# The shared expert's four later units stand one each in experts 6 to 9, instead of all four in expert 7

## The chip, the cores and the metric

The kernel runs on one core of one Trainium2 chip. Its time is the device time of one execution in microseconds (us). The engines are TensorE (PE; its weight loads stand apart as PEld), VectorE (DVE), ScalarE (ACT), GpSimd (POOL) and SyncE (SP), which here does nothing but issue transfers.

## The reference, cut to what matters

The whole computation is four blocks over 256 rows of 768 features, each a graph layer and a feed-forward layer. The change is in the feed-forward layer of the second block, where each of 16 experts picks its 32 best rows, and a shared expert of half an expert's width sees all 256:

```python
def _L1_ffn_ref(hidden_states, gate_weight, Wg, Wu, Wd, Ws_g, Ws_u, Ws_d):
    x = hidden_states.reshape(n, d)                      # n = 256, d = 768
    scores = jax.nn.sigmoid(x @ gate_weight.T)           # 16 experts
    capacity = math.ceil(n / E * TOP_K)                  # 32 rows an expert
    topk_score, topk_ids = jax.lax.top_k(scores.T, capacity)
    xg = x[topk_ids]
    gate = jax.nn.silu(jnp.einsum('ecd,efd->ecf', xg, Wg))    # 3072 wide
    up = jnp.einsum('ecd,efd->ecf', xg, Wu)
    out = jnp.einsum('ecf,edf->ecd', gate * up, Wd)
    out = out * topk_score[..., None]
    y = jnp.zeros((n, d), x.dtype).at[topk_ids.reshape(-1)].add(out.reshape(-1, d))
    shared = jax.nn.silu(x @ Ws_g.T) * (x @ Ws_u.T) @ Ws_d.T   # 1536 wide
    return y + shared
```

## The kernel before

All weights lie in device memory as 288 units of 128 x 4608 floats, 2304 KB each, in the order in which they are used. They pass through a ring of four slots in SBUF (`ring`, `RING = 4`). SP goes through the units in order (L361): it waits until the slot's last user has counted `slot{s}_used` up and then issues the unit's transfer, which counts `slot{s}_full` up when it has landed. So never more than four units are held or under way, and a unit can be issued only when the unit four places ahead of it has been used up.

In the second block's feed-forward layer an expert has 24 tiles of 128 of its 3072 columns, taken in 6 groups (`GROUPS`) of 4 tiles. A group needs two units: 48 products for gate and up (L885), 24 on each unit, the Silu on ACT (L1351), its product with up on DVE (L1666), a transposition on PE (L890), a copy on ACT (L1353), and 16 products with the down weights (L896). Both slots are given back at the end of L896. At the end of an expert DVE copies its result (L1673), and PE adds it to the 256 rows with 8 products (L924, `y1_ready`); then it turns the next expert's scores (L905), which ACT copies to `pwe` (L1348).

The shared expert has 12 tiles in 6 units of two tiles. Two units are worked off ahead of the experts, while the rows are being ranked. The other four (`SH_UNITS`) stand between groups of an expert. Such a unit has 48 products of the full height and 256 columns for gate and up (`sh_gu`, L826), a Silu (L1344) and a product (L1629) for each of its two tiles, and 16 products of 384 columns for down (`sh_down`, L836); its slot is given back at their end. It uses the same PSUM banks 0 and 1 as the groups, and bank 1 also holds what is copied to `pwe`, hence its wait for `pwe_ready`.

Counts of products are those of the trace, where each product of the program's order stands as two.

The order is written out by hand. On PE the experts run in pairs (`experts1`): a loop over the pairs 0 to 2 (L929), the pair of experts 6 and 7 written out with `mixed`, and a loop over the pairs 4 to 7 (L932). ACT and DVE have a loop over experts 0 to 6, expert 7 (`MIX`) written out, and a loop over experts 8 to 15. `pair_unit` and `shared_unit` say which unit of the weights is whose; the host lays the weights out by the same functions.

## Time and profile before

| | us |
|---|---|
| median of three runs | 2760.07 (2759.48 to 2764.86) |
| the profiled execution | 2766.64, its span 2765.1, granted clock 0.888 |
| PE busy | 2176.6 (79% of the span) |
| PEld busy | 1294.6 (47%) |
| DVE, ACT, POOL busy | 523.3 (19%), 532.6 (19%), 289.1 (10%) |
| L885, the experts' gate and up | 373.8 busy, idle ahead of it 281.4, of which 278.0 for the ring's transfers |
| L896, the experts' down | 188.7 busy |
| transfers | 686.22 MB, 248 GB/s over the span |

The experts take the time from about 820 to 1950 us. Expert 7 runs from 1286 to 1392. The profile's lines give an instruction by its line in the kernel, its engine, its operation, what it writes and reads, and how often it stands there. A granted clock of 1.00 is TensorE's 2.4 GHz, 0.50 its lower level of 1.2 GHz; means over a stretch lie between. "issue" is a wait for which the profile shows no releaser.

### The profile page before, as it was taken

The page shows a single profiled execution, that of the slowest core. Times are in us where ns is not written, and L with a number is a line of the kernel's source. Part 1 is how long each engine was busy: PE and PEld are TensorE (multiplying, and loading weights), DVE is VectorE, ACT ScalarE, POOL GpSimd, SP SyncE. Part 2 cuts the span into 40 slices and gives each one's busy share as a digit, 9 for nine tenths or more (in the row PEclk, how much of TensorE's full clock was granted, in tenths as well). Part 3 has the DMA queues.
Part 4 walks back from the last instruction along what each step waited for, and adds up shares of the span by engine and source line. Part 5 has one row for each costly group of instructions (what it writes and reads, how often), then busy time and mean ns, then how long its engine had stood idle before and what let it go on. Part 6 is the DMA issues. An engine that isn't in the chain of part 4 may idle for free.

```text
span 2765.1 us, 34121 instructions
## 1 busy us (share of the span) xinstructions
PE 2176.6 (79%) x14544; PEld 1294.6 (47%) x14544; DVE 523.3 (19%) x875; ACT 532.6 (19%) x935; POOL 289.1 (10%) x382
## 2 busy tenths in 40 slices
PE   9999999997685655666955665656669999999967
PEld 5843575345562222223622222222456777777743
DVE  6047402762640000000000000000520000000021
ACT  1079414961310000000000000000211111111100
POOL 1147402740100000000000000000100000000000
PEclk9999999998797787878988778787769999999979
DMA  6510022002029999999899999999303777777713
GB/s 183 154 69 1 35 103 103 1 1 103 1 81 420 427 420 416 419 426 397 332 421 417 411 425 386 424 396 422 128 35 143 293 284 288 290 281 294 286 62 148
DMA packets 80314, 686.22 MB, mean 248 GB/s; under 512 B 42953, under 2 KB 42953, under 8 KB 43346
## 3 DMA queue, kind: packets, MB, share of 16 engines
q1 hardware_dynamic: 80210, 684.67, 61.7%
q8 instruction: 86, 1.41, 0.2%
q14 instruction: 18, 0.15, 0.0%
HBM read 683.86 MB, written 0.79 MB: 248 GB/s over the span
## 4 chain that ended last, share of the span: by engine, by line
PE 54%; DMA 26%; ACT 9%; DVE 6%; issue 5%; SPq 1%; POOL 0%; DVEq 0%; POOLq 0%; ACTq 0%
DMA ring<-in_weights 26%; PE ps L1069 9%; PE ps L1047 9%; PE ps L518 7%; PE ps L885 5%; ACT ps L1269 5%; PE ps L896 4%; PE ps L826 2%; PE ps L653 2%; ACT gate_in L1244 2%; PE ps L667 1%; PE ps L633 1%; PE ps L530 1%; PE ps L562 1%; PE ps L836 1%
## 5 line engine op out<-in xcount | busy, mean ns | idle before, releaser
L885 PE MATMUL ps<-ring,scratch 128*32 128x256 f32 x4608 | 373.8, 473 | 281.4 <-DMA ring<-in_weights 278.0
L885 PEld LDWEIGHTS ps<-ring,scratch 128*32 128x32 f32 x4608 | 161.3, 132 | 492.6 <-DMA ring<-in_weights 348.4
L1069 PEld LDWEIGHTS ps<-scratch,ring 128*128 128x128 f32 x2304 | 286.1, 192 | 50.1 <-issue 1.6
L1069 PE MATMUL ps<-scratch,ring 128*128 (+1 forms) x2304 | 286.9, 275 | 0.8 <-issue 0.8
L1047 PE MATMUL ps<-ring,scratch 128*128 128x384 f32 x768 | 278.2, 486 | 0.0
L1543 DVE TENSOR_TENSOR scratch<-ps,qTs 128x1024 f32<-128x1024 f32 x192 | 231.2, 1223 | 204.8 <-ACT ps L1269 202.8
L896 PE MATMUL ps<-ring,scratch 128*32 128x384 f32 x1536 | 188.7, 621 | 35.2 <-ACT scratch L1353 35.2
L1666 DVE TENSOR_TENSOR scratch<-scratch,ps 128x128 f32<-128x128 f32 x96 | 27.6, 288 | 977.4 <-ACT scratch L1351 977.4
L1269 ACT ACTIVATE ps<-ps,bgr 128x1024 f32<-128x1024 f32 x192 | 204.8, 1083 | 30.4 <-PE ps L653 28.8
L653 PE MATMUL ps<-sel,gate_in 64*128 64x512 f32 x768 | 199.4, 624 | 10.8 <-DVE scratch L1543 9.8
L1351 ACT ACTIVATE scratch<-ps 128x128 f32<-128x128 f32 x96 | 26.6, 277 | 817.0 <-PE ps L885 817.0
L1047 PEld LDWEIGHTS ps<-ring,scratch 128*128 128x128 f32 x768 | 131.9, 191 | 52.9
L1404 ACT ACTIVATE scratch<-ps,sm 128x128 f32<-128x128 f32 x192 | 70.5, 367 | 435.2 <-PE ps L1069 435.2
L436 POOL TENSOR_TENSOR scratch<-scratch 128x512 f32<-128x512 f32 x96 | 121.7, 1268 | 301.1 <-DVE scratch L1543 294.8
L416 POOL TENSOR_TENSOR gate_in<-gate_in,mask 32x256 f32<-32x256 f32 x192 | 113.4, 606 | 61.3 <-ACT gate_in L1218 53.3
L653 PEld LDWEIGHTS ps<-sel,gate_in 64*128 64x128 f32 x768 | 62.8, 185 | 109.4 <-DVE scratch L1543 68.4
L463 POOL COPY scratch<-scratch 128x192 f32 (+1 forms) x16 | 5.5, 346 | 1027.4 <-DVE scratch L1673 971.2
L667 PE MATMUL ps<-scratch,stack 128*32 128x256 f32 x1152 | 101.5, 387 | 4.5 <-DVE scratch L1543 2.9
L1769 DVE COPY scratch<-ps 128x384 f32<-128x384 f32 x8 | 4.5, 558 | 515.2 <-PE ps L1047 515.2
L896 PEld LDWEIGHTS ps<-ring,scratch 128*32 128x32 f32 x1536 | 46.2, 126 | 111.6 <-ACT scratch L1353 57.2
L518 PE MATMUL ps<-scratch,ring 128*128 128x256 f32 x432 | 93.8, 379 | 1.4 <-ACT scratch L1232 1.4
L890 PE MATMUL ps<-ident,scratch 128*128 128x128 f32 x96 | 36.8, 383 | 68.8 <-DVE scratch L1666 68.8
(257 smaller groups left out, 1947.1 us busy)
## 6 DMA issues: line engine op xcount, KB each, us to landing
ring<-in_weights SPq DMA_DIRECT2D x288, 2304.0 KB, 10.6
qTs<-in_qT SPq DMA_DIRECT2D x32, 96.0 KB, 3.1
x<-in_x SPq DMA_DIRECT2D x1, 768.0 KB, 4.7
out<-x SPq DMA_DIRECT2D x1, 768.0 KB, 3.3
sm<-in_small SPq DMA_DIRECT2D x1, 347.0 KB, 5.3
bgr<-in_small SPq DMA_DIRECT2D x16, 0.8 KB
scratch<-in_edges SPq DMA_DIRECT2D x1, 51.0 KB, 1.9
b2r<-in_rows SPq DMA_DIRECT2D x1, 24.0 KB
```

The costliest lines, as they stand in the source:

```text
L416: g.tensor_tensor(g_rows(k, h, 1 - q % 2, pr)[:, 2 * ap:2 * ap + 2, :, :], q_nat[pr, 2 * h + ap, fs].rearrange("p (j n) -> p j n", n=NB) . ...
L436: g.tensor_tensor(prod(c)[:, bs, 0:4, :], prod(c)[:, bs, 0:4, :], prod(c)[:, bs, 12:16, :], ALU.add).then_inc(sem("gate_add"), 1)
L518: last = mm(feat(bank)[:, n, :], w[:, k * D + n * P:k * D + (n + 1) * P], act[:, k, :], start=start and k == 0 and n % 2 == 0, stop=stop a ...
L653: last = mm(ps[:, pair_banks(g) + t, :], g_in[rows, k % 2, h, e, f], sel[rows, e, :, :], start=True, stop=True)
L667: last = mm(ps[t * NB:(t + 1) * NB, 2, (c % 2) * N:(c % 2 + 1) * N], stack[:, :], prod(c)[:, :, i, :], start=4 <= i < 8, stop=i < 4, skip_ ...
L885: last = mm(ps[32 * j:32 * j + 32, 0, 0:2 * P], xe[par][:, 3 * part + kk, :], ring[:, u % RING, b:b + 2 * P], start=part == 0 and kk == 0, ...
L896: last = mm(ps[32 * j:32 * j + 32, 2 + c, 0:HD], e_hT[:, 32 * j:32 * j + 32], ring[:, u % RING, b:b + HD], start=gi == 0, stop=gi == GROUP ...
L1047: last = mm(ps[:, 2 + c, 0:HD], mid2[F % 2], unit2(U)[:, b:b + HD], start=F == 0, stop=F == FT2 - 1)
L1069: last = mm(ps[:, F % 2, 0:CAP2], unit2(U)[:, b:b + P], xsel2[:, k, bass.ds(i * CAP2, CAP2)], start=k == 0, stop=k == KD - 1)
L1269: A(ps[:, b:b + 2, :], ps[:, b:b + 2, :], ACT.Sigmoid, bias=bgr[:, c % 4, c // 4:c // 4 + 1]).then_inc(sem("gate_sig"), 1)
L1404: A(mid2[F % 2], ps[:, F % 2, 0:CAP2], ACT.Relu, bias=S("fb1")[:, bass.ds(i * FT2 + F, 1)]).then_inc(sem("mid2" + t), 1)
L1543: tt(prod(c)[:, bs, :, :], ps[:, b:b + 2, :].rearrange("p a (i n) -> p a i n", n=NB), q_re[:, c % 4, c // 4, :].rearrange("p (b i) -> p b ...
```

## The change

`MIX` becomes 6, and `MIXED` is the range of experts 6 to 9. Each of these four has one shared unit behind its first group, where expert 7 had one behind each of its first four groups. On PE the pair of experts 8 and 9 is now written out as well, and the second loop covers pairs 5 to 7; on ACT and DVE experts 6 to 9 are written out, the first loop covers experts 0 to 5 and the second 10 to 15. The weights are laid out in the new order.

```diff
--- before.py
+++ after.py
@@ -49,8 +49,9 @@
 CAP3 = P // 2
 SH_FT = 12
 SH_EARLY = 4
-MIX = E1 // 2 - 1
 SH_UNITS = (SH_FT - SH_EARLY) // 2
+MIX = E1 // 2 - 2
+MIXED = range(MIX, MIX + SH_UNITS)
 UB = 36
 UW = UB * P
 RING = 4
@@ -81,12 +82,12 @@
 
 def pair_unit(e, g):
 
-    return U_E1 + 2 * (e * GROUPS + g) + (min(g, SH_UNITS) if e == MIX else SH_UNITS if e > MIX else 0)
+    return U_E1 + 2 * (e * GROUPS + g) + min(max(e - MIX + (g > 0), 0), SH_UNITS)
 
 
 def shared_unit(f):
 
-    return U_SH + f // 2 if f < SH_EARLY else pair_unit(MIX, (f - SH_EARLY) // 2) + 2
+    return U_SH + f // 2 if f < SH_EARLY else pair_unit(MIX + (f - SH_EARLY) // 2, 0) + 2
 
 
 
@@ -863,15 +864,16 @@
 
 
             BODY = 4 * GROUPS
-            assert BODY % RING == 0 and MIX % 2 == 1
+            assert BODY % RING == 0 and MIX % 2 == 0 and SH_UNITS % 2 == 0
 
 
 
             def experts1(i, after, mixed=False):
 
                 def pair_at(par, gi):
-                    return pair_unit(0, 0) + 2 * (par * GROUPS + gi) + after + \
-                        (min(gi, SH_UNITS) if mixed and par else 0)
+                    if mixed:
+                        return pair_unit(i * 2 + par, gi) - i * BODY
+                    return pair_unit(0, 0) + 2 * (par * GROUPS + gi) + after
 
                 def group(par, gi):
                     done = i * (2 * GROUPS) + (par * GROUPS + gi + 1)
@@ -908,9 +910,9 @@
                     last.then_inc(sem("pwe_turn"), 1)
                     for gi in range(GROUPS):
                         group(par, gi)
-                        if mixed and par and gi < SH_UNITS:
+                        if mixed and gi == 0:
                             pe.wait_ge(sem("pwe_ready"), e + 1)
-                            f = SH_EARLY + 2 * gi
+                            f = SH_EARLY + 2 * (e - MIX)
                             for q in range(2):
                                 sh_gu(f + q, 0)
                                 sh_gu(f + q, 1)
@@ -928,8 +930,9 @@
 
             with pe.Fori(0, MIX // 2) as i:
                 experts1(i, 0)
-            experts1(MIX // 2, 0, True)
-            with pe.Fori(MIX // 2 + 1, E1 // 2) as i:
+            for i in range(MIX // 2, (MIX + SH_UNITS) // 2):
+                experts1(i, 0, True)
+            with pe.Fori((MIX + SH_UNITS) // 2, E1 // 2) as i:
                 experts1(i, SH_UNITS)
 
             gat(1, 4)
@@ -1351,9 +1354,9 @@
                     A(e_silu, ps[:, 0, 0:P], ACT.Silu).then_inc(sem("e1_silu"), 1)
                     act.wait_ge(sem("e1_turn"), e * GROUPS + (gi + 1))
                     A(e_hT, ps[:, 1, 0:P], ACT.Copy).then_inc(sem("e1_hT"), 1)
-                    if mixed and gi < SH_UNITS:
-                        sh_silu(SH_EARLY + 2 * gi)
-                        sh_silu(SH_EARLY + 2 * gi + 1)
+                    if mixed and gi == 0:
+                        sh_silu(SH_EARLY + 2 * (e - MIX))
+                        sh_silu(SH_EARLY + 2 * (e - MIX) + 1)
 
             for f in range(SH_EARLY):
                 sh_silu(f)
@@ -1362,8 +1365,9 @@
                 A(xsel[:, k, :], ps[:, 2 + k % 2, :], ACT.Copy).then_inc(sem("xsel_even"), 1)
             with act.Fori(0, MIX) as i:
                 expert1(i)
-            expert1(MIX, True)
-            with act.Fori(MIX + 1, E1) as i:
+            for e in MIXED:
+                expert1(e, True)
+            with act.Fori(MIX + SH_UNITS, E1) as i:
                 expert1(i)
 
             gat(1, 4)
@@ -1664,9 +1668,9 @@
                     v.wait_ge(sem("e1_silu"), e * GROUPS + (gi + 1))
 
                     tt(e_h, e_silu, ps[:, 0, P:2 * P], ALU.mult).then_inc(sem("e1_act"), 1)
-                    if mixed and gi < SH_UNITS:
-                        sh_act(SH_EARLY + 2 * gi)
-                        sh_act(SH_EARLY + 2 * gi + 1)
+                    if mixed and gi == 0:
+                        sh_act(SH_EARLY + 2 * (e - MIX))
+                        sh_act(SH_EARLY + 2 * (e - MIX) + 1)
 
                 v.wait_ge(sem(f"slot{last_unit % RING}_used"),
                           e * (2 * GROUPS // RING) + (last_unit // RING + 1))
@@ -1674,9 +1678,10 @@
 
             with v.Fori(0, MIX) as i:
                 expert1(i, pair_unit(0, GROUPS - 1) + 1)
-            expert1(MIX, pair_unit(MIX, GROUPS - 1) + 1 - MIX * 2 * GROUPS, True)
-            with v.Fori(MIX + 1, E1) as i:
-                expert1(i, pair_unit(MIX + 1, GROUPS - 1) + 1 - (MIX + 1) * 2 * GROUPS)
+            for e in MIXED:
+                expert1(e, pair_unit(e, GROUPS - 1) + 1 - e * 2 * GROUPS, True)
+            with v.Fori(MIX + SH_UNITS, E1) as i:
+                expert1(i, pair_unit(E1 - 1, GROUPS - 1) + 1 - (E1 - 1) * 2 * GROUPS)
             v.wait_ge(sem("combined"), E1)
             residual()
 
```

PE before, in expert 7: from the first group's transposition over the first shared unit to the second group. Line 826 is the shared gate and up, 836 the shared down.

```order
L890 MATMUL ps<-ident,scratch 128x128 [waits e1_act]
L896 MATMUL ps<-ring,scratch 32x384 [waits e1_hT]
L896 MATMUL ps<-ring,scratch 32x384 x7
L826 MATMUL ps<-xT,ring 128x256 [waits slot0_full,pwe_ready]
L826 MATMUL ps<-xT,ring 128x256 x23
L836 MATMUL ps<-ring,scratch 128x384 [waits sh_act]
L836 MATMUL ps<-ring,scratch 128x384 x3
L836 MATMUL ps<-ring,scratch 128x384 [waits sh_act]
L836 MATMUL ps<-ring,scratch 128x384 x3
L885 MATMUL ps<-ring,scratch 32x256 [waits slot1_full]
L885 MATMUL ps<-ring,scratch 32x256 x11
```

And the part that follows at once, the second shared unit behind the second group:

```order
L890 MATMUL ps<-ident,scratch 128x128 [waits e1_act]
L896 MATMUL ps<-ring,scratch 32x384 [waits e1_hT]
L896 MATMUL ps<-ring,scratch 32x384 x7
L826 MATMUL ps<-xT,ring 128x256 [waits slot3_full,pwe_ready]
L826 MATMUL ps<-xT,ring 128x256 x23
L836 MATMUL ps<-ring,scratch 128x384 [waits sh_act]
L836 MATMUL ps<-ring,scratch 128x384 x3
L836 MATMUL ps<-ring,scratch 128x384 [waits sh_act]
L836 MATMUL ps<-ring,scratch 128x384 x3
```

PE now, in each of experts 6 to 9 (here expert 6), where L827 is the old L826, L837 the old L836, L887 the old L885:

```order
L892 MATMUL ps<-ident,scratch 128x128 [waits e1_act]
L898 MATMUL ps<-ring,scratch 32x384 [waits e1_hT]
L898 MATMUL ps<-ring,scratch 32x384 x7
L827 MATMUL ps<-xT,ring 128x256 [waits slot0_full,pwe_ready]
L827 MATMUL ps<-xT,ring 128x256 x23
L837 MATMUL ps<-ring,scratch 128x384 [waits sh_act]
L837 MATMUL ps<-ring,scratch 128x384 x3
L837 MATMUL ps<-ring,scratch 128x384 [waits sh_act]
L837 MATMUL ps<-ring,scratch 128x384 x3
L887 MATMUL ps<-ring,scratch 32x256 [waits slot1_full]
L887 MATMUL ps<-ring,scratch 32x256 x11
L887 MATMUL ps<-ring,scratch 32x256 [waits slot2_full]
```

The first shared unit stands as it did, behind L898 of the first group and ahead of the second group's L887. What moved are the other three: behind the second group's L898 now comes the third group, and the next shared unit stands six groups and a change of expert later.

ACT before, in expert 7, where L1344 is the shared Silu, L1351 and L1353 belong to a group:

```order
L1348 ACTIVATE scratch<-ps 128x256 [waits pwe_turn]
L1351 ACTIVATE scratch<-ps 128x128 [waits e1_gu]
L1353 ACTIVATE scratch<-ps 128x128 [waits e1_turn]
L1344 ACTIVATE scratch<-ps 128x256 [waits sh_act,sh_gu] x2
L1351 ACTIVATE scratch<-ps 128x128 [waits e1_gu]
L1353 ACTIVATE scratch<-ps 128x128 [waits e1_turn]
L1344 ACTIVATE scratch<-ps 128x256 [waits sh_act,sh_gu] x2
L1351 ACTIVATE scratch<-ps 128x128 [waits e1_gu]
L1353 ACTIVATE scratch<-ps 128x128 [waits e1_turn]
L1344 ACTIVATE scratch<-ps 128x256 [waits sh_act,sh_gu] x2
```

ACT now, in expert 6, where the shared Silu is L1347 and L1354 and L1356 belong to a group:

```order
L1351 ACTIVATE scratch<-ps 128x256 [waits pwe_turn]
L1354 ACTIVATE scratch<-ps 128x128 [waits e1_gu]
L1356 ACTIVATE scratch<-ps 128x128 [waits e1_turn]
L1347 ACTIVATE scratch<-ps 128x256 [waits sh_act,sh_gu] x2
L1354 ACTIVATE scratch<-ps 128x128 [waits e1_gu]
L1356 ACTIVATE scratch<-ps 128x128 [waits e1_turn]
L1354 ACTIVATE scratch<-ps 128x128 [waits e1_gu]
L1356 ACTIVATE scratch<-ps 128x128 [waits e1_turn]
L1354 ACTIVATE scratch<-ps 128x128 [waits e1_gu]
L1356 ACTIVATE scratch<-ps 128x128 [waits e1_turn]
```

Here too one pair of shared steps stands in an expert where there were four. DVE has the same order.

## Rows read from the trace of the kernel before

**Rows 1.** The page: the chain that ended last, by line

```profile
DMA ring<-in_weights 26%; PE ps L1069 9%; PE ps L1047 9%; PE ps L518 7%; PE ps L885 5%; ACT ps L1269 5%; PE ps L896 4%; PE ps L826 2%; PE ps L653 2%; ACT gate_in L1244 2%; PE ps L667 1%; PE ps L633 1%; PE ps L530 1%; PE ps L562 1%; PE ps L836 1%
```

**Rows 2.** Busy times by stretch: clock share, DMA share and GB/s stand last

```profile
core 0: us, PE busy (x) PEld busy (x) DVE busy (x) ACT busy (x) POOL busy (x), PEclk, DMA share, GB/s
1227.00:1295.00 68.00, 39.94 (x400) 15.46 (x399) 2.69 (x7) 3.71 (x13) 0.82 (x3) 0.82 1.01 424
1295.00:1363.00 68.00, 64.62 (x397) 45.37 (x398) 3.39 (x9) 3.96 (x12) 0.00 (x0) 0.97 0.82 333
1363.00:1431.00 68.00, 46.65 (x419) 23.75 (x421) 3.24 (x8) 3.92 (x13) 0.82 (x3) 0.90 0.94 391
```

**Rows 3.** The DMA view of 1218 to 1392: GB/s in 40 slices of 4.35 us

```profile
GB/s 415 458 406 424 453 390 419 436 432 415 424 436 427 373 436 436 419 436 424 428 364 8 364 406 428 419 64 339 398 432 386 81 385 403 420 369 68 385 407 441
```

**Rows 4.** Timeline of PE in expert 6: start, length, instruction, the wait before it

```profile
1266.53 2.79 PE L885 MATMUL ps<-ring,scratch 128*32 128x256 f32 x24 [3.98 <-DMA ring<-in_weights]
...
1270.88 2.79 PE L896 MATMUL ps<-ring,scratch 128*32 128x384 f32 x16 [0.37 <-ACT scratch L1353]
...
1277.52 1.50 PE L885 MATMUL ps<-ring,scratch 128*32 128x256 f32 x24 [1.47 <-DMA ring<-in_weights]
...
1280.43 1.50 PE L896 MATMUL ps<-ring,scratch 128*32 128x384 f32 x16 [0.37 <-ACT scratch L1353]
```

**Rows 5.** Timeline of PE in expert 7, its shared units

```profile
1295.12 12.29 PE L826 MATMUL ps<-xT,ring 128*128 128x256 f32 x48 [2.21 <-DMA ring<-in_weights]
...
1318.14 10.63 PE L826 MATMUL ps<-xT,ring 128*128 128x256 f32 x48
1328.60 5.32 PE L836 MATMUL ps<-ring,scratch 128*128 128x384 f32 x16
1333.85 2.80 PE L885 MATMUL ps<-ring,scratch 128*32 128x256 f32 x48
...
1339.49 10.63 PE L826 MATMUL ps<-xT,ring 128*128 128x256 f32 x48
```

**Rows 6.** An issue of SP, and the ring's landings of 1312 to 1383

```profile
1334.10 0.33 SPq L361 DMA_DIRECT2D ring<-in_weights  x1
...
DMA to landing us min/median/max: 9.1/9.9/15.1
```

**Rows 7.** Timeline of PE at the change into experts 5 and 6

```profile
1143.77 2.79 PE L885 MATMUL ps<-ring,scratch 128*32 128x256 f32 x24 [4.00 <-DMA ring<-in_weights]
...
1152.10 4.88 PE L924 MATMUL ps<-scratch 128*128 128x384 f32 x8 [1.20 <-DVE scratch L1673]
...
1157.13 2.80 PE L885 MATMUL ps<-ring,scratch 128*32 128x256 f32 x48
...
1210.40 2.37 PE L885 MATMUL ps<-ring,scratch 128*32 128x256 f32 x24 [3.99 <-DMA ring<-in_weights]
...
1221.27 2.80 PE L885 MATMUL ps<-ring,scratch 128*32 128x256 f32 x48
```

**Rows 8.** The branches of the two expert loops, and PE at 1670

```profile
L929 PEldq COMPARE_BRANCH  x3: 83/220/245, 948.8 to 1218.4; - x3
...
L932 PEldq COMPARE_BRANCH  x4: 79/3862/7623, 1530.9 to 1944.1; - x4
...
1670.61 0.68 PE L905 MATMUL ps<-ident,scratch 128*128 128x128 f32 x2 [5.25 <-issue]
1671.22 3.64 PE L885 MATMUL ps<-ring,scratch 128*32 128x256 f32 x32
1676.78 1.07 PE L885 MATMUL ps<-ring,scratch 128*32 128x256 f32 x16 [1.92 <-issue]
```

**Rows 9.** DMA views of 1392:1531 (first row) and 1663:1803, 40 slices of 3.5 us

```profile
q8 instruction: 6, 0.10, 0.3%
...
GB/s 425 400 427 400 84 74 358 448 437 421 421 432 395 432 427 421 421 427 432 453 427 432 415 427 437 421 427 415 427 432 437 353 442 421 410 432 448 406 432 427
...
q8 instruction: 9, 0.15, 0.5%
```

## The prediction

> **What bounds the kernel now.** I read the page first: the chain that ended last is spread over many lines, with 26% for the weight ring's transfers at its head [rows 1], so there are stretches with different limits. The table by stretches then places the change. Just ahead of expert 7 the ring's transfers run without a pause, 424 GB/s with PE busy for only 40 of 68 us [rows 2]. There the DMA is the bound, and a microsecond counts only if it stops the transfers. In the two stretches that hold expert 7 the rate falls to 333 and 391 GB/s while PE is busy for 64.6 of 68 us in the first: for that time PE is the bound. The third view shows how: between 1292 and 1379 us the row of rates has four holes, down to 8, 64, 81 and 68 GB/s, where its neighbours have 364 to 432 [rows 3]. Four holes, four shared units.
>
> **The pace of the ring.** In the undisturbed stretch PE resumes on the landings of two groups' second units at 1266.53 and 1277.52 [rows 4]: 10.99 us for the two units of a group, 5.5 us for a unit. A group needs less of PE: from the landing of its second unit to the end of its down product it takes 4.4 us with the fast clock (1277.52 to 1281.93) and up to 7.1 us with the slow one (1266.53 to 1273.67).
>
> **What the four units cost now.** From one shared unit's first product to the next are 21.35 us (1318.14 to 1339.49) [rows 5]: 10.46 for gate and up (L826), 5.25 for down (L836), 5.64 for the group between. In that time three units are taken up, which the ring could land in 3 x 5.5 = 16.5. So each costs 4.85 us of transfer time, and four cost 19.4. The stretches say the same: (424 - 333)/424 x 68 = 14.6 and (424 - 391)/424 x 68 = 5.3, together 19.9 us [rows 2]. I take 19.5.
>
> **What they cost one per expert.** The order of PE shows the place: the shared unit stands behind the first group's down product as before, but then five ordinary groups and the change of expert follow, and in these PE has time to spare. That spare time can't be saved up before: the ring has four slots, so what matters is one chain. Let the second unit of the first group land at 0. Its two slots come free at 4.4 to 7.1 and take the third and fourth transfer behind it; the shared unit lands at 5.5 and one more at 11. PE starts on the shared unit at 5.5, ends at 5.5 + 10.46 + 5.25 = 21.2, and SP issues the next load 0.25 later (product ends 1333.85, issue at 1334.10 [rows 5, 6]): 21.5. From issue to landing, when the queue is empty, are 9.1 us at the least and 9.9 in the middle of that stretch [rows 6]: it lands at 30.6 to 31.4. It is the fifth transfer behind 0, and without a pause would land at 27.5. The hole is thus 3.1 to 3.9 us; I take 3.5. The next group is then worked off at once (5.64 us), and its two loads are issued at 27.1, 3.5 us ahead of the landing before them. The same happens behind each shared unit now, and there is one hole per unit there [rows 3], so I expect no second one. Four times 3.5 is 14.
>
> The sum: 19.5 - 14 = 5.5 us gained; with the ends of the terms 19.9 - 12.4 = 7.5 and 19.4 - 15.6 = 3.8. The profiled execution took 2766.64 (span 2765.1 and 1.5 around it) and would take 2761.1. It lies 6.6 above the median of the runs shown, 2760.07, which would become **2754.5**.
>
> **What costs nothing.** The counts of products, of ACT's and DVE's shared steps and of loads are the same; SP's list is unchanged, only the weights lie in another order. A wait for `pwe_ready` stands ahead of the shared unit in four experts instead of one: ACT copies it at the expert's start, while the whole first group of PE (10 us with its waits for DMA) hides it; the copy is one of 128x256 elements, as long as a shared unit's Silu, and without that cover would cost well under 1 us. Behind it on PE stand the shared products, and behind those the groups. PE's code grows by one pair of experts written out; what that does to the fetching of code is the second rival below.
>
> **Bounds of the unknown.** The trace never shows a shared unit right behind a change of expert; the nearest rows are two changes. In the one into expert 5 the last group ran at the slow clock, the combining products L924 took 4.88 instead of 2.82, and the new expert's first products began at 1157.13, while their second unit, two paces after 1143.77, was due at 1154.8: 2.4 us late [rows 7]. I count the better: at the change into expert 6, where the new order begins, the last group's unit landed at 1210.40, so that the new one's second is due two paces later, at 1221.4, and PE starts at 1221.27 [rows 7]. The other price is the clock. The first shared unit began after 2.21 us of idleness and took 12.29 instead of 10.46 [rows 5]. So a cold start costs 1.8. Four times both would be 17, so a hole lies between 3.1 and 8.1 us; I take no surcharge, as behind the first group PE idles for only about a microsecond, and after idle times of 1.47 us it ran at its fast 1.50 [rows 4].
>
> **Rivals.**
>
> 1. *The holes only move.* Now one of four units starts cold. If all four do, because PE has waited before each, three more pay 1.8: 5.4, and the time is 2760. Two starts that are 2.4 late give the same. For it: the granted clock is 0.82 just ahead of expert 7 and 0.97 inside [rows 2], and waits of 4 us are followed by products that take 2.79 instead of 1.50 [rows 4]. Against: the wait ahead of the shared unit is about 1 us.
>
>    The Trainium skill, "TensorE: Matmul & The Clock Gate", section "HAM oscillation — how this bites in real kernels", speaks for this rival: work cut into portions with waits for data between them starts each portion at 1.2 GHz, where one long portion pays that once. The trace agrees for the groups, as the last two figures show.
>
> 2. *The jump back of the second loop.* The loop over experts 8 to 15 jumps back three times now; its branch took 7.6 us in the worst case, and PE then idled 5.25 us, and 1.92 more after another 2 + 32 products; in the loop over experts 0 to 5 the branch took 0.25 at most [rows 8]. In the second loop's first turn 6 packets of code were loaded, and in the third 9 [rows 9]: code that had been there was fetched again. Such a jump costs the ring some 6.4 us: in three slices of 3.5 us the rate is 84, 74 and 358 instead of 424 [rows 9]. After the change the loop has one turn less, and its code lies one written-out pair of experts further on: 800 products and 800 weight loads. If both remaining jumps find their code, 12.8 us go: 2742; if one does, 2748; if both miss, as two of three do now, nothing changes. Which it is depends on how the loop lies on the packets. 1,600 instructions in 6 to 7 packets make some 250 a packet. The second stall lies 2 + 32 pairs behind the jump, so a packet begins there, and the loop starts about 70 instructions ahead of one. Moved on by 1,600, which is six packets and 60 to 100 instructions, it starts close to a packet's edge: just ahead of it the loop touches eight packets, just behind it seven, like the loop that never missed. The present loop lost its code in two jumps of three, so I hold two misses for likelier, but the margin is a few instructions.
>
>    The Trainium skill, "Runtime: NRT & Kernel Launch", section "Instruction fetch mechanics", gives PE a first-in-first-out store of 2,048 instructions in blocks of 256, and says that a taken branch to what lies outside makes the engine wait for a fetch. By it the shifted loop starts a handful of instructions ahead of an edge, touches eight blocks and has a ninth fetched ahead, one too many: two misses, 2754.5. The packet counts of the present loop agree with such a store.
>
> 3. *Slower.* If all four shared units begin 2.4 us late, because the change of expert (L924 at the slow clock, then the first group) ends after the shared unit has landed, and cold as well, a hole is 3.5 + 2.4 + 1.8 = 7.7, four are 31 against 19.5 now: 2771. It decides from a delay of 1.4 us per unit (5.5/4); with 2.4 alone the four give 23.6 and 2764. For it: the change at 1152 [rows 7]. Against: it needs each expert to end with a slow group, and behind a shared unit the phase of fast and slow groups begins anew.
>
> **How the numbers follow.** The forecast has 0.50 (2751 to 2757.5), the first rival 0.20 (2758 to 2761), the second 0.17 (2742 or 2748), the slower one 0.13 (2764 to 2771). Within 0.2% (5.5 us, about what a measurement of this kernel can tell from no change) is 2754.6 to 2765.6, and the forecast lies on that edge: half of it and all of rival 2 are faster, 0.42; three quarters of rival 3 are slower, 0.10; the rest, 0.48, is the same. The range for 8 in 10 takes in the unknown prices, one jump that finds its code, and the lower end of rival 3: 2744 to 2764.
>
> **What would show it.** In the profile after, the row of rates has four single holes some 70 us apart, in experts 6 to 9, each about 0.6 of one of the present ones; no stretch of 68 us below 395 GB/s in experts 6 to 9. The next load is issued 16 us after the shared unit's first product. The first products L827 last 10.5 to 10.6 in each expert; 12.3 would be the cold start. The first product of a shared unit follows a wait of up to 1.1 us for DMA; no wait and a late start would be rival 1 or 3. The branch of the second loop (L935) has two jumps back of 7.6 us; 0.2 would be rival 2. The forecast is wrong if the holes are gone, if they are as deep as now, or if the difference arises outside experts 6 to 9.

## The result: 13 us slower, made by TensorE's code and not by the units' places

The changed kernel took 2767.19 us in the median of 20 runs (2757.84 to 2784.61), the kernel before, timed with it, 2754.44 (20 runs, 2740.96 to 2767.90). The ratio is 1.0048, 95% interval [1.0029, 1.0067]: slower by about 13 us, where 5.5 us faster was forecast. The time lies outside the range of 2744 to 2764.

The forecast had also set out from a median of three runs, 2760.07; over twenty it is 2754.44. Taken off that, the forecast gain of 5.5 us gives 2748.9, and the result lies 18 us above it.

The two profiled executions alone would mislead. The one of before took 2766.64, near the upper end of its own runs; the one of after took 2759.97 (span 2758.3), near the lower end of its own. The profile after, the page's chain by line; it answers to [rows 1]:

```profile
DMA ring<-in_weights 25%; PE ps L1072 9%; PE ps L1050 9%; PE ps L519 7%; PE ps L887 5%; ACT ps L1272 5%; PE ps L898 4%; PE ps L827 2%; PE ps L654 2%; ACT gate_in L1247 2%; PE ps L668 1%; PE ps L531 1%; PE ps L634 1%; PE ps L563 1%; PE ps L837 1%
```

Nothing stands out: the shares are those of before, with the ring at 25% in place of 26%. The stretches say more. Four that hold experts 6 to 9 of after, with the columns of [rows 2]:

```profile
1210.00:1280.00 70.00, 48.84 (x439) 25.63 (x439) 3.24 (x8) 3.92 (x13) 0.82 (x3) 0.93 0.97 404
1280.00:1355.00 75.00, 54.00 (x448) 27.77 (x452) 3.53 (x9) 4.47 (x15) 0.82 (x3) 0.84 0.96 396
1355.00:1430.00 75.00, 52.70 (x488) 27.21 (x476) 3.52 (x9) 4.47 (x15) 0.82 (x3) 0.90 0.97 407
1430.00:1505.00 75.00, 51.46 (x468) 26.83 (x464) 3.52 (x9) 4.47 (x15) 0.82 (x3) 0.91 0.98 411
```

The stretch at 333 GB/s is gone, and none is below 395, as the prediction asked. The DMA view of after from 1218 to 1392, GB/s in 40 slices of 4.35 us, beside [rows 3]:

```profile
GB/s 441 415 424 445 203 331 385 441 432 428 441 385 428 436 411 432 377 352 445 386 419 415 136 326 428 428 415 449 428 415 453 419 411 441 415 415 441 428 424 263
```

In place of four holes down to 8, 64, 81 and 68 within 90 us there are single ones some 76 us apart, here down to 203 and 136, and a third beginning at the end. Of the unit in expert 7, and of the first products of the one in expert 8, the timeline of PE in after shows (columns as in [rows 5]):

```profile
1299.23 1.50 PE L898 MATMUL ps<-ring,scratch 128*32 128x384 f32 x16 [0.37 <-ACT scratch L1356]
1300.66 10.63 PE L827 MATMUL ps<-xT,ring 128*128 128x256 f32 x48
1311.13 5.32 PE L837 MATMUL ps<-ring,scratch 128*128 128x384 f32 x16
...
1375.88 10.60 PE L827 MATMUL ps<-xT,ring 128*128 128x256 f32 x48 [1.22 <-DMA ring<-in_weights]
```

The unit starts warm (10.63, not 12.29) and is over 15.8 us after its first product, but no wait stands ahead of it: it is a little late. The other three of the four units had waited 0.88 to 1.22 us for their transfer. By the times at which the loads landed, experts 6 to 9 took 303.4 us from the last load of expert 5 to that of expert 9 (unit 89 to unit 141 of the ring's 288), and 312.0 in the profile of before. So in its own place the change gave 8.6 us in this pair of profiles. The loss must then be made elsewhere. The branches of the expert loops in after:

```profile
L931 PEldq COMPARE_BRANCH  x3: 83/220/240, 943.9 to 1212.7; - x3
L935 PEldq COMPARE_BRANCH  x3: 83/6357/7479, 1653.0 to 1940.3; - x3
```

and what PE did at the two jumps back of the second loop, its timeline in after around the changes into experts 12 and 14:

```profile
1652.78 2.82 PE L926 MATMUL ps<-scratch 128*128 128x384 f32 x8 [1.20 <-DVE scratch L1677]
1660.63 0.68 PE L907 MATMUL ps<-ident,scratch 128*128 128x128 f32 x2 [5.03 <-issue]
1666.54 4.29 PE L887 MATMUL ps<-ring,scratch 128*32 128x256 f32 x48 [5.23 <-issue]
...
1803.14 0.69 PE L907 MATMUL ps<-ident,scratch 128*128 128x128 f32 x2 [3.88 <-issue]
1809.04 4.72 PE L887 MATMUL ps<-ring,scratch 128*32 128x256 f32 x48 [5.21 <-issue]
```

Both jumps miss: the branch takes 6 to 7 us in place of 0.22, which is read as the code at its target being loaded again, as in [rows 8, 9]. Each costs two idle pieces, 5.03 + 5.23 and 3.88 + 5.21 us, where a miss of before cost 5.25 + 1.92 [rows 8], the other one 5.14 + 1.39. The ring sees it. The DMA view of after from 1645 to 1785, slices of 3.5 us:

```profile
GB/s 427 415 400 405 427 389 68 0 137 427 415 432 442 421 421 406 442 448 315 421 411 427 432 426 406 411 427 432 400 426 432 432 427 432 379 416 415 437 432 442
```

Three slices at 68, 0 and 137 where before had 84, 74 and 358 [rows 9]: at 424 GB/s that is 8.8 us of transfers lost against 6.2.

### The profile page after: what moved, and what is told of

Same layout as the page of the kernel before. It is cut to its first block, busy times and chain, and to the rows that moved or that the text cites. A ratio compares the mean times of both kernels' runs of the same rounds, so it can differ in the third digit from the quotient of the medians.

```text
span 2758.3 us, 34044 instructions
## 1 busy us (share of the span) xinstructions
PE 2169.0 (79%) x14544; PEld 1287.0 (47%) x14544; DVE 522.9 (19%) x875; ACT 532.7 (19%) x935; POOL 288.9 (10%) x382
## 4 chain that ended last, share of the span: by engine, by line
PE 54%; DMA 25%; ACT 9%; DVE 6%; issue 5%; SPq 1%; POOL 0%; DVEq 0%; POOLq 0%; ACTq 0%
DMA ring<-in_weights 25%; PE ps L1072 9%; PE ps L1050 9%; PE ps L519 7%; PE ps L887 5%; ACT ps L1272 5%; PE ps L898 4%; PE ps L827 2%; PE ps L654 2%; ACT gate_in L1247 2%; PE ps L668 1%; PE ps L531 1%; PE ps L634 1%; PE ps L563 1%; PE ps L837 1%
## 5 line engine op out<-in xcount | busy, mean ns | idle before, releaser
L887 PE MATMUL ps<-ring,scratch 128*32 128x256 f32 x4608 | 373.0, 473 | 283.7 <-DMA ring<-in_weights 273.1
L887 PEld LDWEIGHTS ps<-ring,scratch 128*32 128x32 f32 x4608 | 161.7, 131 | 496.0 <-DMA ring<-in_weights 346.9
L898 PE MATMUL ps<-ring,scratch 128*32 128x384 f32 x1536 | 190.2, 625 | 35.2 <-ACT scratch L1356 35.2
L1354 ACT ACTIVATE scratch<-ps 128x128 f32<-128x128 f32 x96 | 26.6, 277 | 821.9 <-PE ps L887 821.9
L898 PEld LDWEIGHTS ps<-ring,scratch 128*32 128x32 f32 x1536 | 46.4, 127 | 112.2 <-ACT scratch L1356 57.2
```

Source lines behind the costliest of these rows:

```text
L887: last = mm(ps[32 * j:32 * j + 32, 0, 0:2 * P], xe[par][:, 3 * part + kk, :], ring[:, u % RING, b:b + 2 * P], start=part == 0 and kk == 0, ...
L898: last = mm(ps[32 * j:32 * j + 32, 2 + c, 0:HD], e_hT[:, 32 * j:32 * j + 32], ring[:, u % RING, b:b + HD], start=gi == 0, stop=gi == GROUP ...
```

## The experiments

The engine's instructions are loaded in packets of a fixed size. Theory A: the loss is made at the second expert loop's jumps back, because its code now begins just ahead of a packet's edge. Its rival, theory B: the units' new places cost it. There are 16 runs; a median is one of 12 executions (once 10, once 6) where it has a ratio beside it, and a single time otherwise. Between executions of one kernel the time has a standard deviation of 5 to 11 us (4 in the one timed six times), so a difference of two kernels timed together is known to about 6 us. Some pairs were timed on different chips, where the mean of the kernel before was 2751.6 to 2758.9; the text says so where it matters. Two figures are used throughout, both from the landing times of the ring's loads in each trace: the time of experts 6 to 9 as above, and the time that experts 12 and 14 took beyond the pace of 5.49 us a unit, from 10.99 for two [rows 4] (the jumps back lie at their beginning), which was 19.0 us in after and 14.0 in before.

Where the edges of code packets lie is worked out thus. The instruction queue q8 moved 6 packets in 0.10 MB and 9 in 0.15 [rows 9], 16 KB each. The second stall of before at 1676.78, behind 2 + 32 pairs of weight load and product [rows 8], fixes one edge. In after it stands behind 2 pairs (1666.54), so the edge is 64 instructions nearer, while the loop moved on by 1,600: the other 1,536 are six packets, an estimate of 256 instructions for each. The other edges lie at multiples of 256 from the first. In the compiled programs the second loop's first instruction stands 72 ahead of an edge before the change (its last 17 instructions reach into an eighth packet), and 5 ahead of one after it (83 reach into the eighth). These counts were made in the compiled programs; of them the profile rows show only behind how many products the second stall comes.

### The changed kernel again, and the loop's place alone

**The changed kernel once more:**

> The changed kernel once more, as the measure for the other three. Theory A (code): the 13 us are made at the two jumps back of TensorE's second expert loop, at the change from expert 11 to 12 and from 13 to 14; in the profiled execution TensorE waited there 5.03 + 5.23 us and 3.88 + 5.21 us in 'issue'. Theory B (place): the units in their new place cost it, in experts 6 to 9. Both: about 1.005 times before (some 2767 us beside 2754), and in the profile both jumps miss again, with about 10 us each of idle time in two pieces.

Measured: 2768.58 us, 1.0052 [1.0026, 1.0077]; experts 12 and 14 took 21.1 us over the pace. The loss repeats, and so do both misses:

```profile
L935 PEldq COMPARE_BRANCH  x3: 83/5966/6642, 1654.6 to 1939.4; - x3
```

**12 instructions ahead of the loop:**

```diff
+            for _ in range(24):
+                pe.wait_ge(sem("onehot1_ready"), 1)
             with pe.Fori((MIX + SH_UNITS) // 2, E1 // 2) as i:
                 experts1(i, SH_UNITS)
```

> The changed kernel with 24 waits on a semaphore that has long been reached, which come out as 12 instructions, ahead of TensorE's second expert loop. The order of all work is unchanged; only the instructions of the loop stand 12 further on, so that its first one, which stood 5 ahead of the edge of a code packet of 256, stands 7 behind one, and the loop touches 7 packets in place of 8. Theory A (code): both jumps back come at once (the branch at the second loop's end shows 0.2 us for all three), and the time falls by the price of two misses, 13 to 20 us: 0.993 to 0.998 times before, 2735 to 2750 us. Theory B (place): as the changed kernel, 1.005 times before, 2767 us; the branches' times may change but the span doesn't.

Measured: 2752.85 us, 0.9997 [0.9972, 1.0022]. The branch of the second loop in this kernel:

```profile
L937 PEldq COMPARE_BRANCH  x3: 83/215/217, 1673.4 to 1940.7; - x3
```

No jump misses, and 15.7 us are gone against the same kernel with the loop 12 instructions earlier, on the same chip. That is within the 13 to 20 us expected as the price of two misses; the time itself lies above the 2735 to 2750 named with it. The order of the work is the same in both. Experts 12 and 14 took 2.4 us over the pace in place of 21.1. As the explanation of the loss theory B falls: it is made by where the loop stands in its code packets.

### The kernel before, with the loop moved

**78 instructions** (the same edit with 156 waits ahead of `with pe.Fori(MIX // 2 + 1, E1 // 2)`) and **66 instructions** (132 waits):

> The kernel before with 156 waits that come out as 78 instructions ahead of TensorE's second expert loop: its first instruction stands 7 behind a packet's edge, 7 packets are touched, and none of its jumps back should miss. The 78 waits cost at most some 3 us once, ahead of expert 10. Theory A: 0 to 10 us faster than before (before's own median already holds some hits), 0.996 to 1.000; the branch at the loop's end shows 0.2 us for all three. Theory B: no difference from before within 3 us, since the loops' jumps don't matter.

> The kernel before with 132 waits that come out as 66 instructions at the same place: the loop's first instruction stands 5 ahead of a packet's edge, as in the changed kernel, and 8 packets are touched. Against the kernel with 78 it has 12 instructions less and the loop in another place of its packets. Theory A: two or three jumps back miss, each with two idle pieces on TensorE of about 5 us, and the time is 15 to 25 us above that with 78 (and 10 to 20 us above before: 1.003 to 1.007). Theory B: the same as the one with 78, within 3 us, as before.

Measured: 2754.47 us with 78, 0.9992 [0.9967, 1.0016]; 2781.83 with 66, 1.0108 [1.0074, 1.0141] (6 runs). Twelve waits fewer make it 27.4 us slower. The branch with 78:

```profile
L934 PEldq COMPARE_BRANCH  x4: 76/215/217, 1528.8 to 1937.2; - x4
```

The branch with 66:

```profile
L934 PEldq COMPARE_BRANCH  x4: 83/6360/6955, 1524.4 to 1956.0; - x4
```

and, with 66, PE at the change into expert 12:

```profile
1673.63 0.69 PE L905 MATMUL ps<-ident,scratch 128*128 128x128 f32 x2 [3.95 <-issue]
1680.31 4.36 PE L885 MATMUL ps<-ring,scratch 128*32 128x256 f32 x48 [5.99 <-issue]
```

All three jumps miss, with the pair of pieces that after has (3.72 to 4.43 and 5.38 to 5.99 us): 27.4 / 3 = 9.1 us of the whole time each, a little above the 15.7 / 2 = 7.9 of after. The kernel before, untouched in its order of work, is made slower than the changed one by the loop's place alone. Against the expectation the size was above its 15 to 25.

**20 instructions** (40 waits), for the size of a miss and its chance:

> The kernel before with 40 waits, 20 instructions, ahead of the second expert loop. Its first instruction then stands 52 ahead of a packet's edge (in the kernel before 72, in the one with 66 instructions 5), and its last 37 instructions reach into the eighth packet (before: 17, missing at 2, 0 and 1 of the three jumps in three profiles). If it is a race between the jump and the fetch that the last edge sets off, twice the reach gives more misses: two or three in the profile, each of one long idle piece of about 5 us and a short one below 2 us, since the next edge is far, some 7 us of ring each in place of 9: 2765 to 2776, 1.004 to 1.008. If misses depend on something else than the reach, it stays at before's 2755 with 0 to 1 misses.

Measured: 2771.22 us, 1.0045 [1.0018, 1.0072]. The branch of this kernel, and under it its timeline of PE at the change into expert 10:

```profile
L934 PEldq COMPARE_BRANCH  x4: 76/5911/6295, 1523.0 to 1943.0; - x4
```

```profile
1529.16 0.68 PE L905 MATMUL ps<-ident,scratch 128*128 128x128 f32 x2 [3.51 <-issue]
1529.77 2.75 PE L885 MATMUL ps<-ring,scratch 128*32 128x256 f32 x22
1534.68 2.54 PE L885 MATMUL ps<-ring,scratch 128*32 128x256 f32 x26 [2.16 <-issue]
```

All three jumps miss now. The second piece comes behind 22 products, where before had it behind 32 [rows 8]. 20 instructions are ten pairs of weight load and product, so the edge stands just where it should; that confirms that 40 waits moved the loop by 20 instructions. The second piece is shorter (2.16, and 3.37 and 3.09 at the other two jumps) than the 4.9 to 6.0 at an edge some 5 instructions behind. That fits a next packet which is on its way while the rest of the first is run, though no row shows the fetch itself. Over the kernel with 78 it is 16.8 us, 5.6 a jump, where 7 was expected; the two were timed on different chips.

### Is a miss of the kernel before chance?

> The kernel before, unchanged, for one more profile. In the profile that the prediction was read from, two of the three long jumps back of TensorE's second expert loop missed (branches 79/3862/7623), yet the kernel with 78 instructions ahead of the loop, in whose profile none misses (76/215/217), has the same median, 2754.5 beside 2754.6. Theory A: the misses of before are chance, since only its last 17 instructions reach into the eighth packet, and most executions have none or one; then this profile shows three jumps of 0.2 us, or one that misses, and a time of 2741 to 2757. Theory B: before always misses two, and the 78 instructions cost as much (14 us) as two misses; then this profile shows 79/3862/7623 again.

> The same once more, since one profile can't tell chance from rule. Theory A: not the same number of misses in all three profiles of before. Theory B: two misses each time, of experts 12 and 14.

Measured: 2752.4 and 2769.86 us, one run each. The second loop's branch in the first:

```profile
L932 PEldq COMPARE_BRANCH  x4: 83/215/221, 1525.4 to 1930.7; - x4
```

and in the second:

```profile
L932 PEldq COMPARE_BRANCH  x4: 83/218/8171, 1530.7 to 1948.0; - x4
```

With the profile that the prediction was read from (79/3862/7623 [rows 8]) these are two, none and one misses in three executions of one program: it is chance, and theory A holds here too. With 17 instructions in the eighth packet it missed 2, 0 and 1 times of three; with 37, in one profile, three of three. A race between the jump and the fetch at the last edge would do this; it is a reading and not shown.

### The loop written out, before and after

```diff
-            with pe.Fori(MIX // 2 + 1, E1 // 2) as i:
+            for i in range(MIX // 2 + 1, E1 // 2):
                 experts1(i, SH_UNITS)
```

and the same for the changed kernel's loop.

> The kernel before with TensorE's second expert loop written out six times, so that nothing there jumps back. Theory A: as the one with 78 instructions ahead of the loop, within 4 us: 2748 to 2756, 0.997 to 1.001 times before. If before's median holds misses or the 78 instructions cost something, it comes out up to 8 us below it (0.997). Against: code that is never reused has to be read once per pass, 10 us for each 256 instructions here, beside 5 us that one packet took at a miss; if that falls behind anywhere, it is slower than before.

> The changed kernel with the same loop written out. Against the one above it differs by the units' places alone. The profiles so far give experts 6 to 9 some 9 us less in the changed kernels (landing of the last unit of expert 5 to that of expert 9: 305 us in the mean of three, 314 in three of before). Theory A with the forecast's own sum: 5 to 9 us faster than the written-out before, 2742 to 2748, 0.996 times before. Theory B (the place gives nothing or costs): the same as the written-out before within 3 us, or slower by up to 13, 2750 to 2768. The two padded kernels stood at -1.6 us with an uncertainty of about 5.

Measured: 2754.7 us, 0.9995 [0.9968, 1.0023], and 2752.64, 0.9982 [0.9956, 1.0008]. Without any jump the changed order is 2.1 us faster in the medians; the difference of the means is -2.3 with an uncertainty of 5.8. That is short of the 2742 to 2748 that the forecast's own sum would have given. Written-out code is no slower than the loop.

### The order alone, once more

> The changed kernel with 156 waits, 78 instructions, ahead of the second expert loop: as many as the kernel before had in its padded version, so that the two differ by the units' places alone, and both touch 7 code packets. Theory A (code alone made the 13 us, the place gives the forecast's 4 to 7 us back): no jump misses, time 2746 to 2752, 0.997 to 0.999 times before. Theory B (place worth nothing without misses): 2753 to 2756, as the two versions so far (2752.9 with 12 instructions, 2752.6 written out), 0.999 to 1.001. Pooled over the two pairs so far the place is worth -1.6 us, uncertainty 4.2; another pair brings this to about 3.5. If the size of the pad matters, it is slower than with 12 instructions by up to 3 us.

> The kernel before with 300 waits, 150 instructions, ahead of the second expert loop: first instruction 79 behind a packet's edge, 7 packets again. It tells what the waits themselves cost, and gives the other half of the pair. If they cost nothing that counts, 2752 to 2757 as with 78 (2754.5), ratio 1.000; if each of them costs time on the path (about 30 ns), 2 to 3 us above it. Both theories of the change say no misses here.

Measured: 2756.52 us, 0.9993 [0.9966, 1.0019], above the 2746 to 2752 of a gain, and 2766.68, 1.0022 [0.9987, 1.0057], far above the 2752 to 2758 expected. The second shows that the waits are not free. PE ahead of expert 8 in the kernel with 150:

```profile
1397.84 2.82 PE L924 MATMUL ps<-scratch 128*128 128x384 f32 x8 [1.20 <-DVE scratch L1675]
1414.51 0.69 PE L905 MATMUL ps<-ident,scratch 128*128 128x128 f32 x2 [13.85 <-issue]
```

13.85 us of idleness, where 78 instructions had 3.85 at this place and 3.87 in the changed kernel. The two kernels with 78 therefore show the same idle time and may be compared with each other: 2756.52 and 2754.47, in the means +1.8 with an uncertainty of 5.0. Together with the written-out pair the changed order is worth -0.2 us, uncertainty 3.8. But the two with 78 were timed on different chips; set against the kernel before as timed with each, they differ by -1.3 with an uncertainty of 7.0. The two pairs that were timed together (12 instructions against 78, and both written out) give -0.8 and -2.3, in the mean -1.6 with an uncertainty of 4.2. The one with 150 can't serve as the partner it was meant to be; its 12.2 us over the one with 78, on another chip, are near the 10.0 us more of idleness, but its profile has experts 10 to 15 shorter by 9.4 us, so that this is no proof of where they arise.

### Where the forecast gain is

> The changed kernel, unchanged, for one more profile. What is open: in two profiles of it experts 6 to 9 take 303.4 and 301.3 us (landing of the last unit of expert 5 to that of the last of expert 9), in the three profiles of its versions without misses 310.5, 311.4 and 310.2, though nothing that runs up to there differs, and in eight profiles of versions of before 310.7 to 312.0 without the waits' own time. Theory C (chance of the clock): whether TensorE is on time and fast ahead of a shared unit changes from run to run, and this profile can show anything from 301 to 311. Theory D (layout): the changed kernel as it was compiled always has 301 to 304 there. Both: the jumps miss twice again, 10 to 12 and 8 to 9 us in the ring.

> The same once more. Theory C: at least one of the two shows over 306 us in experts 6 to 9. Theory D: both show 301 to 304.

> The changed kernel with its second expert loop written out, once more for its profile. Theory C: experts 6 to 9 anywhere from 301 to 311 us (310.2 last time). Theory D: 310 to 312 again.

Measured: 2759.96, 2771.87 and 2752.2 us. Experts 6 to 9 took 307.6, 304.9 and 306.8 us. So the span of 301 to 311 is filled. Both claims of theory D (always 301 to 304, always 310 to 312) are refuted, and the written-out kernel alone shows 310.2 and 306.8: chance (theory C) is at work. A smaller share of the layout isn't excluded: the changed kernel as it was compiled has 301.3 to 307.6 in four profiles, its versions without misses 306.8 to 311.4 in four, a mean of 304.3 against 309.7. The time of experts 6 to 9, all profiles without extra work in that stretch (the 310.7 has 20 instructions of waits in it):

| units' places | profiles | us | mean |
|---|---|---|---|
| one each in 6 to 9 | 8 | 301.3, 303.4, 304.9, 306.8, 307.6, 310.2, 310.5, 311.4 | 307.0 |
| four in 7 | 5 | 310.7, 310.8, 311.4, 311.5, 312.0 | 311.3 |

The new places gain 4.3 us there on average, between 0 and 10, but only 1.6 in the four versions without misses. In the execution with 310.2 (the written-out loop) the timeline of PE has, ahead of the unit in expert 7:

```profile
1305.67 2.57 PE L887 MATMUL ps<-ring,scratch 128*32 128x256 f32 x24 [2.34 <-DMA ring<-in_weights]
1308.94 0.48 PE L892 MATMUL ps<-ident,scratch 128*128 128x128 f32 x1 [0.70 <-DVE scratch L1670]
1309.78 2.79 PE L898 MATMUL ps<-ring,scratch 128*32 128x384 f32 x16 [0.37 <-ACT scratch L1356]
1312.50 10.75 PE L827 MATMUL ps<-xT,ring 128*128 128x256 f32 x48
```

and in the second profile of the same kernel, with 306.8, ahead of the unit in expert 8:

```profile
1371.50 2.80 PE L887 MATMUL ps<-ring,scratch 128*32 128x256 f32 x48
1375.02 0.33 PE L892 MATMUL ps<-ident,scratch 128*128 128x128 f32 x1 [0.72 <-DVE scratch L1670]
1375.71 1.50 PE L898 MATMUL ps<-ring,scratch 128*32 128x384 f32 x16 [0.37 <-ACT scratch L1356]
1378.62 10.60 PE L827 MATMUL ps<-xT,ring 128*128 128x256 f32 x48 [1.41 <-DMA ring<-in_weights]
```

The same 16 products (L898) take 2.79 us at a granted clock of 0.50 and 1.50 at one of 1.00. In the first case PE comes to the unit late and finds it there; in the second it waits 1.41 us for it. Late units are one half of the prediction's first rival; its other half, units that start cold, doesn't occur: in all eight profiles the first products L827 take 10.60 to 10.75 us. Whether the late, cold groups ahead of the units are the cause was tried by giving TensorE more to do ahead of them, in the changed kernel with its second loop written out:

```diff
                     for part in range(2):
                         u = pair_at(par, gi) + part
+                        if mixed and (gi == GROUPS - 1 or gi == 0 and part == 1):
+                            for _ in range(16):
+                                mm(ps[:, 0, 3 * P:4 * P], xT[:, 0, 0:P], xT[:, 0, 0:P], start=part == 0, stop=True,
+                                   skip_group_check=True)
                         pe.wait_ge(sem(f"slot{u % RING}_full"), i * (16 * BODY // RING) + 16 * (u // RING + 1))
```

> The changed kernel with the loop written out, and in experts 6 to 9 16 added matmuls of 128x128 (results unused) in each of three places where TensorE waits for the ring ahead of a shared unit: both halves of the last group, and the second half of the first. They take 0.9 us at full clock or 1.8 us at half, where the waits are 1.9 to 4.0 us. Theory E (the holes after the units are long because TensorE comes to them at a low granted clock and late, as in the rows where the second down projection ahead of the unit takes 2.79 us in place of 1.50): with more work ahead the clock is up when the unit comes, the four holes of 3 to 5 us shrink to 1 to 3, experts 6 to 9 take 300 to 304 us, and the time is 4 to 8 us below the written-out one (2752.6): 2745 to 2749, 0.995 to 0.997 times before. Rival: the added work makes TensorE later, or the clock is not granted for it, or is taken back inside the unit; then holes stay or grow, 2753 to 2760.

Measured: 2768.6 us, 1.0058 [1.0026, 1.0090], outside both expectations; experts 6 to 9 took 321.8 us in the profile, which is that of the longest of the ten executions (2784.51). PE ahead of the unit in expert 8 of this kernel:

```profile
1391.43 3.84 PE L884 MATMUL ps<-xT 128*128 128x128 f32 x32
1395.20 1.50 PE L891 MATMUL ps<-ring,scratch 128*32 128x256 f32 x24
...
1398.12 1.50 PE L902 MATMUL ps<-ring,scratch 128*32 128x384 f32 x16 [0.37 <-ACT scratch L1360]
1399.54 10.63 PE L827 MATMUL ps<-xT,ring 128*128 128x256 f32 x48
```

The clock is up (granted 1.00, and 1.50 us again), but each place costs 3.84 us at full clock where the expectation had 0.9, and the unit is late for that. The test was mis-sized. With 4 added products in place of 16:

> The same three places with 4 added matmuls each in place of 16. The run with 16 missed its own test: each place took 3.84 us at full clock (0.24 us a matmul, in two passes), more than the waits of 1.9 to 4.0 us they were to fill, all four units then began with no wait for the ring at all, and experts 6 to 9 took 321.8 us. Four take 0.96 us at full clock. Theory E (a low clock ahead of the units eats the gain): the down projection ahead of the units takes 1.50 us each time, at least three of the four units wait for their transfer, experts 6 to 9 take 301 to 305 us, and the time is up to 4 us below the written-out version (2752.6 and 2752.2): 2747 to 2753, 0.996 to 0.999 times before. Rival (added work on the path delays the release of the ring whatever the clock): 309 to 313 us in experts 6 to 9, units late, 2754 to 2760.

Measured: 2753.14 us, 0.9991 [0.9964, 1.0019]; experts 6 to 9 took 306.5 us, two of four units waited for their transfer. In expert 6 of this kernel PE still had:

```profile
1218.54 4.59 PE L930 MATMUL ps<-scratch 128*128 128x384 f32 x8 [1.20 <-DVE scratch L1681]
...
1230.15 10.63 PE L827 MATMUL ps<-xT,ring 128*128 128x256 f32 x48
```

The combining products at the change into it ran at a granted clock of 0.61 (4.59 us in place of 2.82) and the unit was late. The figures lie between both expectations: nothing is shown for the theory, and nothing against it. No kernel of the series is faster than the kernel before by more than the uncertainty; the written-out changed one comes nearest, at 0.9982 [0.9956, 1.0008].

## Why the prediction was wrong

**The size of the holes: near.** The forecast had the four units cost 14 us in place of 19.5, a gain of 5.5. By the landing times the four cost 15.6 in the mean of the eight profiles, and 19.5 in that of the five old ones: 3.9 gained, and 4.3 for the whole of experts 6 to 9 (8.6 in the first pair of profiles). The first products lasted 10.6, the next load's slot came free some 16 us after them, and the holes stood one per unit and about 76 us apart, not 70. A hole was made up otherwise than in the forecast: its first load lost 3.1 us in the mean, not 3.5, and one or both of the next two, of which it expected nothing, another 0.8.

**Late and cold units: partly right, and their price taken at nothing.** The holes did not keep to the bounds of 3.1 to 8.1 us: their first loads lost 1.1 to 5.1, all loads of a hole together 2.0 to 6.0. The surcharge of zero was a little too low, as the mean of 3.9 against 3.5 shows. In the profile with 310.2 the holes lost about 4.0, 3.8, 2.9 and 4.7 us in their first load, in that with 301.3 only 1.9, 1.1, 2.7 and 3.0. That is the late start of the first rival, which comes and goes from execution to execution; its cold start, 12.3 us for the first products, was in none of them.

**The gain at the end: not seen.** Without misses, the changed order is worth -0.2 us with an uncertainty of 3.8, or -1.6 with 4.2 in the pairs timed together. A gain of 5.5 is thus at the edge of what the medians allow, neither seen nor firmly excluded; the 1.6 of the versions without misses in experts 6 to 9 agrees with them. Experts 10 to 15, with no miss, took 396.2 to 405.6 us in four profiles of the old places (the first new profile of before, with 78 and 150 instructions, written out) and 403.4 to 411.3 in four of the new (with 12 instructions, twice written out, with 4 products). The new ones are some 4 us longer in the mean, and 2 without the 396.2 of the kernel with 150 instructions; why, and whether it is more than chance in so few profiles, stays open.

**The step that failed: the second rival's "if both miss, as two of three do now, nothing changes", and with it the forecast, which rested on it.** Its working was right up to this: the loop moves to just ahead of an edge, touches eight packets, and misses twice. Two things in the last sentence were wrong.

First, the misses of before were taken for its rule. They were read in one execution, 2766.64 us long; two more show none and one. Its median, 2755.0 over the 113 runs that were timed with the experiments, is that of the same kernel written out without jumps (2754.7) within an uncertainty of some 4 us. So there was on average less than one miss in the median to set against the new ones, though the forecast took a difference worked out on that one profile off the median.

Second, a miss was priced at 6.4 us wherever the loop stands. At an edge 5 instructions behind the target the second packet is missed as well, and the ring loses about 8 a jump beyond what these experts lose without misses. In experts 12 and 14 the changed kernel took 19.0, 21.1, 20.5 and 21.2 us over the pace in four profiles, five profiles of its versions without misses 2.4, 1.4, 7.0, 7.7 and 2.6: 20.4 - 4.2 = 16.2 us (the one with 16 added products had 8.3). The medians say the same, 2768.58 - 2752.85 = 15.7. With the 13 us of the result this leaves some 3 us for the misses that before has by chance and for what the new places give.

Loops of seven packets came back in 0.22 us at every jump, those with 37 or more instructions in an eighth missed each time (7.5 us at most in after), and only the 17 of before left it to chance. The Trainium skill, "Runtime: NRT & Kernel Launch", section "Instruction fetch mechanics", gives PE a store of 2,048 instructions in blocks of 256, and makes a taken branch stall where its target is outside the current window of two pages. The runs agree with a store of eight blocks, one of them fetched ahead, and not with a window of two: the loops of seven packets would have missed at each jump.

**The third rival (slower by late and cold units, 2764 to 2771) gave the measured time for a reason that wasn't there.** Its place was experts 6 to 9, and these became shorter, not longer, in the profile of after.

## What to carry to other kernels

Read where a loop's code stands in the packets, not only how long it is: with the same work in the same order, 12 more instructions ahead of the loop took nearly 16 us off here, and in the kernel before 66 in place of 78 added over 27. An edit that adds straight code ahead of a loop can move it onto an edge, so time it once more with a few instructions put ahead of the loop, or with the loop written out, before judging the edit. And a rare event in one profile is a draw, not a rate: read a second and a third profile before setting its price against a median.

## What the runs showed of the hardware

- A jump back whose code is at hand took 0.22 us; one that missed 5.8 to 8.2 us, and TensorE then stood idle once more where the next packet begins: 1.39 to 2.19 us where its edge lay 72 instructions behind the target (1.92 in [rows 8]), 2.16 to 3.37 at 52, 4.9 to 6.0 at some 5.
- Whether a jump misses can be chance: none, one and two of three in three executions of one program, with 17 instructions reaching into an eighth packet; three of three in one execution with 37.
- Waits that are long fulfilled, put ahead of the loop, idled TensorE by 4.52 us for 66 instructions and 3.85 for 78, but by 13.85 us for 150.
- Executions of one kernel differ by 50 us at the ends (2736 to 2786 for the kernel before), and some of it comes from stretches that no edit touched: the 30th load of the ring landed between 867.4 and 879.9 us in the 18 profiles.
